# Tokens and context laid out by partition, constants loaded second, the first layer norm in two halves

## The chip, the cores and the metric

The kernel runs on all eight cores of one Trainium2 chip; each core works on one batch element of 512 tokens and nothing passes between them. The metric is device time in microseconds (us) of the slowest core. A core's engines: TensorE (PE; its weight loads are PEld), VectorE (DVE), ScalarE (ACT), GpSimd (POOL) and SyncE (SP), whose queue issues every transfer here.

## The reference

For each core's x [512, 512] and context [512, 512], with sixteen heads of width 64:

```
x = x + tanh(g_xattn) * xattn(layernorm(x), context, context)     # Wq, Wk, Wv, Wo, softmax over 512 keys
x = x + tanh(g_ffn)   * ffn(layernorm(x))
layernorm(x) = (x - mean) / sqrt(var + 1e-5)
ffn: quantised linear 512 -> 2048 (weights to -1, 0, 1, activations to int8 steps), depthwise conv over 3 tokens, silu, quantised linear 2048 -> 512
```

Everything is float32.

## The kernel before

Every engine's program is written out by hand; semaphores are the only order between engines. A float32 matmul of the attention is made of three matmuls on split operands: a high part (a cast to a shorter float32 form, ScalarE) and a low part (operand minus high part, GpSimd or VectorE), and then high x high, low x high and high x low. So each operand needs both parts: tokens xnH, xnL; context ctH, ctL; weights wKH, wKL and so on.

The tokens are four tiles of 128 rows (`x_sb[:, t]`, t = 0 to 3), the context, already transposed, four chunks of 128 features (`ct_raw[:, c]`). The start of the kernel, which the change touches, goes like this.

- SP (lines 353 to 370) issues the tokens in two halves, the context's first half, the first weight (`load_block(0)`, K of pair 0), the constants (identity matrix, biases, gates; one transfer of 113 KB), the context's second half, and the weights and pieces behind them. The stage buffers are four; `load_block(i)` from i = 4 on waits for the low part of block i - 4.
- VectorE (lines 691 to 711) takes the statistics of all four token tiles, aggregates them, adds epsilon (`var_eps`), makes the low part of context chunk 0, waits for the power, normalises the four tiles into `xn_in`, and then takes the low parts of the four transposed token tiles, of K, Q and V.
- GpSimd (lines 409 to 416) raises `var_eps` to -1/2 (`rstd`), makes the low parts of context chunks 1, 2 and 3, and then of the first weight blocks: K 0, Q 0 and two halves of V 0 (`split_low`). Its queue is strictly in order.
- ScalarE (lines 516 to 533) casts context chunks 0 and 1, the first weight (`split_high(0)`), chunks 2 and 3, scales a bias, which needs the constants, casts the four transposed token tiles (`high_part("X", t)`), and the weights Q and V.
- TensorE (lines 947 to 957) runs 24 matmuls on ones to get warm, waits for the constants, transposes each token tile by the identity, and then runs `project_first("K")`: four matmuls that wait one by one for the high parts of the context, four that wait for all four low parts (`ct_low`), four that wait for the low part of the weight. Then `project_first("Q")` the same way, `project("V", 0)` with 24 matmuls of 256 columns, and the first scores.

After that come 32 steps of the attention and the feed-forward part, which the change leaves as they are.

Of the kernel before, what the change touches and what calls it, by code (L numbers as in the profile page):

```python
# [15 lines left out]
P = 128  # L16
ALU = mybir.AluOpType
ACT = mybir.ActivationFunctionType
F32 = mybir.dt.float32
# [4 lines left out]
NCORES = 8  # L24
S, D = 512, 512
H, DK = 16, 64
HD = H * DK
F = 2048
DC, TC = D // P, S // P
# [4 lines left out]
LN_EPS, QUANT_EPS = 1e-5, 1e-5  # L34
# [124 lines left out]
def wait_apart(eng, sem, value):  # L159

    eng.wait_ge(sem, value)
    eng.nop(nofuse=True)
# [15 lines left out]
def gated_cross_attention_block(nc, x, ctx_t, wq, wk, wv, wo, w1, w2, consts_dram, ident16_in, out):  # L178
    with ExitStack() as stack:
# [17 lines left out]
        x_sb = sb("x_sb", [P, TC, D], F32)  # L197
        cH, cL = sb("cH", [P, NP, S], F32R), sb("cL", [P, NP, S], F32R)
        acts = sb("acts", [P, 4, DC, S], F32R)
        ctH, ctL, xnH, xnL = (acts[:, i] for i in range(4))  # L200
# [4 lines left out]
        consts = sb("consts", [P, sum(CONSTS.values())], F32)  # L205
# [130 lines left out]
        @block.sync  # L336
        def _(sp):
            def load_block(i):

                wait(sp, weight_low, i + 1 - STAGES)  # L340
                sp.dma_start(stage[:, i % STAGES], block_dram(i)).then_inc(stage_in[i % STAGES], 16)

            def load_piece(g):

                if g >= PREP_STAGES:
                    sp.wait_ge(*piece_used(g - PREP_STAGES))
                w, _, j = PIECES[g]
                src = w1[:, j * 512:(j + 1) * 512] if w == "w1" else w2[:, j]
                sp.dma_start(prep[:, g % PREP_STAGES], src).then_inc(prep_in[g % PREP_STAGES], 16)

            half_x = x.rearrange("t p d -> p t d")
            half_ct = ctx_t.rearrange("c p s -> p c s")
            sp.dma_start(x_sb[:, 0:2], half_x[:, 0:2]).then_inc(x_in[0], 16)
            sp.dma_start(x_sb[:, 2:4], half_x[:, 2:4]).then_inc(x_in[1], 16)
            sp.dma_start(ct_raw[:, 0:2], half_ct[:, 0:2]).then_inc(ct_in[0], 16)
            load_block(0)
            sp.dma_start(consts[:], consts_dram).then_inc(consts_in, 16)
            sp.dma_start(ct_raw[:, 2:4], half_ct[:, 2:4]).then_inc(ct_in[1], 16)
            load_block(1)
            load_block(2)  # L360
            load_block(3)
            for g in range(PREP_STAGES):
                load_piece(g)
            sp.dma_start(ident16[:], ident16_in).then_inc(ident16_in_sb, 16)
            load_block(4)
            load_block(5)
            load_block(6)
            load_block(7)
            load_block(8)
            for g in PIECES_AT[-1]:  # L370
                load_piece(g + PREP_STAGES)
            for u in range(UNITS):

                for i in SPLITS.get(u - 2, ()) if u > 1 else ():
                    if i + STAGES < len(BLOCKS):
                        load_block(i + STAGES)
                for g in PIECES_AT[u - 1] if u > 0 else ():
                    if g + PREP_STAGES < len(PIECES):
                        load_piece(g + PREP_STAGES)

            sp.wait_ge(pv_done, H)
            sp.wait_ge(c_low, NP)
            sp.wait_ge(w1_ready, W1_PIECES)
            for i in range(4):
                n = W2_PIECES // 4
                sp.dma_start(w2_stage[:, i * n:(i + 1) * n], w2[:, i * n:(i + 1) * n]).then_inc(w2_in[i], 16)
            for t in range(TC):
                sp.wait_ge(out_done, t + 1)
                sp.dma_start(out[t], act_out[:, OUT_AT + t]).then_inc(stored, 16)
            sp.wait_ge(stored, 16 * TC)  # L390

        @block.gpsimd
        def _(pool):
# [13 lines left out]


            pool.wait_ge(half_set, 2)
            pool.wait_ge(var_done, 1)  # L410
            pool.tensor_tensor(rstd[:], var_eps[:], minus_half[:], ALU.pow).then_inc(rstd_done, 1)
            for c in range(1, DC):
                context_tokens_low(c)
            split_low(0)
            for i in SPLITS[-1][1:]:
# [73 lines left out]
        def _(act):  # L489
            def split_high(i):  # L490
                act.wait_ge(stage_in[i % STAGES], 16 * (i // STAGES + 1))

                wait(act, task_done, last_reader(i))
                act.copy(block_parts(i)[0], stage[:, i % STAGES]).then_inc(weight_high, 1)

            def high_part(kind, which):
                n = nth(kind, which)
                act.wait_ge(task_done, n)
                acc = task_bank(n)
                if kind == "X":  # L500
                    act.copy(xnH[:, :, which * P:(which + 1) * P], acc.rearrange("p (c q) -> p c q", c=DC)).then_inc(task_high, 1)
                elif kind == "V":
                    free_v(act, which)
                    act.copy(v_part(which, 0), acc.rearrange("p (t h d) -> p t h d", t=2, h=4)).then_inc(task_high, 1)  # L504
                else:
                    free_pair(act, which)
                    dst, bias = (qH, bq8) if kind == "Q" else (kH, bk_sb)
                    act.activation(dst[:, which % 2], acc, ACT.Identity, bias=bias[:, which:which + 1]).then_inc(task_high, 1)
# [4 lines left out]
                act.wait_ge(prep_in[g % PREP_STAGES], 16 * (g // PREP_STAGES + 1))  # L513
                act.activation(prep[:, g % PREP_STAGES], prep[:, g % PREP_STAGES], ACT.Abs, accum_out=abs_sum[:, ("w1", "w2").index(w), j:j + 1]).then_inc(summed, 1)  # L514

            for c in range(DC):
                if c == 2:
                    split_high(0)
                act.wait_ge(ct_in[c // 2], 16)
                act.copy(ctH[:, c], ct_raw[:, c]).then_inc(ct_high, 1)  # L520
            act.wait_ge(consts_in, 16)
            act.mul(bq8[:], bq_sb, float(DK) ** -0.5).then_inc(bias_scaled, 1)
            for t in range(TC):
                high_part("X", t)
                if t == 0:
                    split_high(1)
            act.activation(tanh_gates[:], gates, ACT.Tanh).then_inc(gates_done, 1)
            split_high(2)
            split_high(3)
# [121 lines left out]
        def _(dve):  # L651
# [21 lines left out]
            def low_part(kind, which):  # L673
                n = nth(kind, which)
                dve.wait_ge(task_high, n)
                acc = task_bank(n)
                if kind == "X":
                    cols = slice(which * P, (which + 1) * P)
                    dve.tensor_tensor(xnL[:, :, cols], acc.rearrange("p (c q) -> p c q", c=DC), xnH[:, :, cols].bitcast(F32),
                                      ALU.subtract).then_inc(task_low, 1)  # L680
                elif kind == "V":
                    for t in range(2):
                        src = acc[:, t * 4 * DK:(t + 1) * 4 * DK].rearrange("p (h d) -> p h d", h=4)
                        ins = dve.tensor_tensor(v_part(which, 1)[:, t], src, v_part(which, 0)[:, t].bitcast(F32), ALU.subtract)  # L684
                    ins.then_inc(task_low, 1)
                else:
                    (high, low), bias = ((qH, qL), bq8) if kind == "Q" else ((kH, kL), bk_sb)
                    a = which % 2
                    dve.scalar_tensor_tensor(low[:, a], acc, bias[:, which:which + 1], high[:, a].bitcast(F32), ALU.add, ALU.subtract).then_inc(task_low, 1)

            for t in range(TC):
                dve.wait_ge(x_in[t // 2], 16)
                ins = dve.bn_stats(stats[:, t], x_sb[:, t])
            ins.then_inc(stats_done, 1)
            wait_apart(dve, stats_done, 1)
            for t in range(TC):
                ins = dve.bn_aggr(mean_var[:, t], stats[:, t])
            ins.then_inc(mean_done, 1)
            dve.wait_ge(mean_done, 1)
            dve.tensor_scalar(var_eps[:], mean_var[:, :, 1], LN_EPS, float(DK), ALU.add, ALU.mult).then_inc(var_done, 1)  # L700

            dve.wait_ge(ct_high, 1)
            dve.tensor_tensor(ctL[:, 0], ct_raw[:, 0], ctH[:, 0].bitcast(F32), ALU.subtract).then_inc(ct_low, 1)
            dve.wait_ge(rstd_done, 1)
            for t in range(TC):
                dve.tensor_scalar(xn_in[:, t], x_sb[:, t], mean_var[:, t, 0:1], rstd[:, t:t + 1], ALU.subtract, ALU.mult).then_inc(xn_done, 1)  # L706
            for t in range(TC):
                low_part("X", t)
            low_part("K", 0)
            low_part("Q", 0)  # L710
            low_part("V", 0)
# [38 lines left out]
            def split_high(i):  # L750

                dve.wait_ge(stage_in[i % STAGES], 16 * (i // STAGES + 1))

                dve.wait_ge(task_done, last_reader(i))
                dve.wait_ge(weight_high, i)
                dve.tensor_copy(block_parts(i)[0], stage[:, i % STAGES]).then_inc(weight_high, 1)
# [398 lines left out]
```

## Time and profile before

| | |
|---|---|
| time, three runs | 298.94, 301.76, 320.47 us; median 301.76 us |
| span of the profiled execution, slowest core (7) | 297.0 us |
| spans of the eight cores in it | 292.6 to 297.0 us |
| busy, core 7 | PE 249.2 (84%), PEld 188.8, DVE 212.7, ACT 194.4, POOL 164.3 us |
| first scores start, cores 0 to 7 | 24.0 to 27.7 us |

The span runs from a core's first to its last instruction; the time of a run is longer, since it holds what lies around it. A row of the chain of waits gives a start, a duration and what the end of the kernel hung on then. A row of the timeline gives an engine's work in order of time, and in brackets how long the engine had been idle and what released it.

### The profile page before, as it was taken

How to read it: one execution, taken by the hardware profiler on the slowest of the kernel's cores; microseconds unless marked ns; L12 is line 12 of the kernel's file. 1: busy time of each engine (PE TensorE's matmuls, PEld its weight loads, DVE VectorE, ACT ScalarE, POOL GpSimd, SP SyncE). 2: the span in 40 equal slices, each digit the busy share in tenths (PEclk: the TensorE clock that was granted, in tenths of full speed). 3: DMA queues.
4: the chain of work that ended last, by engine and by line, in shares of the span. 5: the costliest groups of instructions: out<-in, count | busy, mean ns of one | idle time of the engine just before them, and what ended most of it. 6: DMA issues, size and time to landing. Idle time of an engine off the chain costs nothing.

```text
span 297.0 us, 4195 instructions; the slowest of 8 cores (292.6 to 297.0 us)
## 1 busy us (share of the span) xinstructions
PE 249.2 (84%) x1348; PEld 188.8 (64%) x1348; DVE 212.7 (72%) x365; ACT 194.4 (65%) x418; POOL 164.3 (55%) x189
## 2 busy tenths in 40 slices
PE   8399875999999999999999749768992967745895
PEld 8278564879778788797787637556871334424342
DVE  1663344486757787999899898952777499998854
ACT  1352767498998878988888855632087587861370
POOL 0391417233836546859476389841389399780460
PEclk9869996899999999999999998959998697985599
DMA  7964042712452204436445253200690000000003
GB/s 149 311 195 108 12 130 46 203 43 68 141 175 76 71 0 128 153 114 211 129 134 163 73 149 96 75 0 3 211 339 18 0 2 0 0 1 0 2 0 141
DMA packets 14070, 28.74 MB, mean 97 GB/s; under 512 B 1632, under 2 KB 1760, under 8 KB 13536
## 3 DMA queue, kind: packets, MB, share of 16 engines
q1 hardware_dynamic: 14048, 28.47, 31.4%
q8 instruction: 11, 0.18, 0.3%
q14 instruction: 11, 0.09, 0.1%
HBM read 27.41 MB, written 1.05 MB: 96 GB/s over the span
## 4 chain that ended last, share of the span: by engine, by line
PE 55%; DVE 19%; DMA 10%; POOL 6%; ACT 5%; issue 4%; SPq 1%; DVEq 0%; POOLq 0%; ACTq 0%
PE banks L926 12%; PE banks L919 9%; PE banks L970 8%; PE banks L979 7%; PE banks L1099 6%; DMA act_out<-in_w 4%; PE banks L990 4%; PE banks L991 4%; DVE conv L853 3%; DVE chunk_max L862 3%; DMA x_sb<-in_x 3%; DMA stage<-in_wo 3%; DVE hidden L846 2%; PE banks L944 2%; DVE probs L706 2%
## 5 line engine op out<-in xcount | busy, mean ns | idle before, releaser
L422 POOL TENSOR_SCALAR probs<-probs,inv_sum 128x512 f32<-128x512 f32 x64 | 44.5, 708 | 69.3 <-DVE inv_sum L721 69.2
L542 ACT ACTIVATE probs<-banks,neg_max 128x512 f32<-128x512 f32 x64 | 43.7, 691 | 13.3 <-DVE neg_max L716 13.0
L979 PE MATMUL banks<-consts,probs 128*128 128x128 f32 x256 | 36.1, 284 | 12.7 <-DVE ptL L726 9.2
L726 DVE TENSOR_TENSOR ptL<-banks,ptH 128x512 fp32r<-128x512 f32 x64 | 41.1, 682 | 3.1 <-ACT ptH L550 2.6
L979 PEld LDWEIGHTS banks<-consts,probs 128*128 128x128 f32 x256 | 30.6, 146 | 18.1 <-POOL probs L422 10.7
L716 DVE TENSOR_REDUCE neg_max<-banks 128x2 f32<-128x1024 f32 x32 | 38.8, 1214 | 4.0 <-PE banks L970 3.9
L550 ACT CAST ptH<-banks 128x512 fp32r<-128x512 f32 x64 | 34.5, 590 | 10.1 <-PE banks L979 10.0
L990 PE MATMUL banks<-ptH,vHL 128*128 128x512 f32 x64 | 27.9, 436 | 0.9 <-DVE context L734 0.8
L991 PE MATMUL banks<-ptL,vHL 128*128 128x512 f32 x64 | 26.8, 419 | 0.0
L919 PE MATMUL banks<-wVH,acts 128*128 128x256 f32 x128 | 25.5, 299 | 0.6 <-POOL wVL L402 0.3
L1088 PE MATMUL banks<-xqT,w1q 128*128 128x512 bf16 x64 | 19.0, 436 | 7.3 <-DVE hidden L846 7.1
L919 PEld LDWEIGHTS banks<-wVH,acts 128*128 128x128 f32 x128 | 21.1, 201 | 1.7 <-issue 1.1
L480 POOL TENSOR_TENSOR conv<-conv,left_tap 128x512 f32<-128x512 f32 x14 | 20.1, 1448 | 3.5 <-ACT conv L629 2.9
L998 PE MATMUL banks<-acts,cH 128*128 128x512 f32 x64 | 20.9, 395 | 0.0
L926 PE MATMUL banks<-acts,wQH 128*128 128x512 f32 x56 | 19.4, 408 | 1.7 <-ACT vHL L504 1.5
L514 ACT ACTIVATE prep<-prep 128x512 f32<-128x512 f32 x32 | 20.4, 638 | 0.0
L926 PE MATMUL banks<-acts,wKH 128*128 128x512 f32 x56 | 19.5, 410 | 0.0
L684 DVE TENSOR_TENSOR vHL<-banks,vHL 128x256 fp32r<-128x256 f32 x16 | 6.0, 420 | 18.5 <-ACT vHL L504 18.5
L853 DVE SCALAR_TENSOR_TENSOR conv<-hidden,consts,conv 128x512 f32<-128x512 f32 x18 | 18.6, 1040 | 0.7 <-POOL conv L480 0.7
L919 PE MATMUL banks<-wVL,acts 128*128 128x256 f32 x64 | 18.7, 292 | 0.0
L734 DVE SCALAR_TENSOR_TENSOR context<-banks,consts,low_rows 64x512 f32<-64x512 f32 x16 | 11.8, 739 | 8.8 <-ACT low_rows L555 8.6
L1099 PE MATMUL banks<-w2q,act_q 128*128 128x512 bf16 x64 | 16.9, 433 | 1.4 <-DVE act_q L887 1.4
(127 smaller groups left out, 594.1 us busy)
## 6 DMA issues: line engine op xcount, KB each, us to landing
prep<-in_w SPq DMA_DIRECT2D x48, 256.0 KB, 3.2
act_out<-in_w SPq DMA_DIRECT2D x4, 1024.0 KB, 11.6
stage<-in_wk SPq DMA_DIRECT2D x8, 256.0 KB, 2.6
stage<-in_wq SPq DMA_DIRECT2D x8, 256.0 KB, 2.8
stage<-in_wv SPq DMA_DIRECT2D x8, 256.0 KB, 4.1
stage<-in_wo SPq DMA_DIRECT2D x8, 256.0 KB, 3.3
x_sb<-in_x SPq DMA_DIRECT2D x2, 512.0 KB, 6.7
ct_raw<-in_ctx_t SPq DMA_DIRECT2D x2, 512.0 KB, 9.6
```

The lines of the kernel that those rows point to most:

```text
L422: pool.tensor_scalar(tile, tile, inv_sum[:, u % 2, q:q + 1], 1.0, ALU.mult, ALU.mult).then_inc(probs_done, 1)
L542: act.activation(probs[:, u % 2, q], scores[:, u % 2, q], ACT.Exp, bias=neg_max[:, u % 2, q:q + 1], accum_out=row_sum[:, u % 2, q:q + 1]). ...
L550: act.copy(pt_tile(ptH, u, q), turned[:, q]).then_inc(pt_high, 1)
L716: dve.tensor_reduce(neg_max[:, u % 2], scores[:, u % 2], AX_X, ALU.max, negate=True).then_inc(max_done, 1)
L726: dve.tensor_tensor(pt_tile(ptL, u, q), turned[:, q], pt_tile(ptH, u, q).bitcast(F32), ALU.subtract).then_inc(pt_low, 1)
L853: ins = dve.scalar_tensor_tensor(conv[:, f % CONV_BUFS], hidden[:, f % HIDDEN_BUFS, j:S + j], taps[:, f, j:j + 1], conv[:, f % CONV_BUFS], ...
L919: mm = pe.matmul(acc[:, i * 4 * DK:(i + 1) * 4 * DK], a[:, c, t * P:(t + 1) * P], b[:, c], start=(n == 0), stop=(n == 3 * DC - 1))
L926: mm = pe.matmul(acc, a[:, c], b[:, c], start=(n == 0), stop=(n == 3 * DC - 1))
L979: mm = pe.transpose(turned[:, q, c], probs[:, u % 2, q, c * P:(c + 1) * P], ident)
L990: pe.matmul(head_out, v, ptH[:, c, h % 2], start=(c == 0), stop=False)
L991: mm = pe.matmul(head_out, v, ptL[:, c, h % 2], start=False, stop=(c == TC - 1))
L1099: return pe.matmul(token_acc[t], act_q[:, f, t * P:(t + 1) * P], w2q[:, f], start=(f == 0), stop=(f == FC - 1))
```

## The change

Tokens and context are stored in memory by partition: each partition's two tiles (or chunks) of a half lie side by side. The constants' transfer is issued second. VectorE does the first layer norm for tiles 0 and 1 and then for tiles 2 and 3, and GpSimd raises to the power twice, two columns each. ScalarE casts per half: two token tiles, two context chunks, one weight. The context's low parts are shared out anew: VectorE 0 and 2, GpSimd 1 and 3 (before: 0, and 1 to 3).

```diff
-            half_x = x.rearrange("t p d -> p t d")
-            half_ct = ctx_t.rearrange("c p s -> p c s")
-            sp.dma_start(x_sb[:, 0:2], half_x[:, 0:2]).then_inc(x_in[0], 16)
-            sp.dma_start(x_sb[:, 2:4], half_x[:, 2:4]).then_inc(x_in[1], 16)
-            sp.dma_start(ct_raw[:, 0:2], half_ct[:, 0:2]).then_inc(ct_in[0], 16)
+            sp.dma_start(x_sb[:, 0:2], x[:, 0:2]).then_inc(x_in[0], 16)
+            sp.dma_start(consts[:], consts_dram).then_inc(consts_in, 16)
+            sp.dma_start(x_sb[:, 2:4], x[:, 2:4]).then_inc(x_in[1], 16)
+            sp.dma_start(ct_raw[:, 0:2], ctx_t[:, 0:2]).then_inc(ct_in[0], 16)
             load_block(0)
-            sp.dma_start(consts[:], consts_dram).then_inc(consts_in, 16)
-            sp.dma_start(ct_raw[:, 2:4], half_ct[:, 2:4]).then_inc(ct_in[1], 16)
+            sp.dma_start(ct_raw[:, 2:4], ctx_t[:, 2:4]).then_inc(ct_in[1], 16)
...
             pool.wait_ge(half_set, 2)
-            pool.wait_ge(var_done, 1)
-            pool.tensor_tensor(rstd[:], var_eps[:], minus_half[:], ALU.pow).then_inc(rstd_done, 1)
-            for c in range(1, DC):
+            for half in range(2):
+                ts = slice(2 * half, 2 * half + 2)
+                pool.wait_ge(var_done, half + 1)
+                pool.tensor_tensor(rstd[:, ts], var_eps[:, ts], minus_half[:, ts], ALU.pow).then_inc(rstd_done, 1)
+            for c in (1, 3):
                 context_tokens_low(c)
             split_low(0)
...
-            for c in range(DC):
-                if c == 2:
-                    split_high(0)
-                act.wait_ge(ct_in[c // 2], 16)
-                act.copy(ctH[:, c], ct_raw[:, c]).then_inc(ct_high, 1)
             act.wait_ge(consts_in, 16)
             act.mul(bq8[:], bq_sb, float(DK) ** -0.5).then_inc(bias_scaled, 1)
-            for t in range(TC):
-                high_part("X", t)
-                if t == 0:
-                    split_high(1)
+            for half in range(2):
+                high_part("X", 2 * half)
+                high_part("X", 2 * half + 1)
+                for c in (2 * half, 2 * half + 1):
+                    act.wait_ge(ct_in[half], 16)
+                    act.copy(ctH[:, c], ct_raw[:, c]).then_inc(ct_high, 1)
+                split_high(half)
...
+            def context_tokens_low(c):
+                dve.wait_ge(ct_high, c + 1)
+                dve.tensor_tensor(ctL[:, c], ct_raw[:, c], ctH[:, c].bitcast(F32), ALU.subtract).then_inc(ct_low, 1)
+
+            def spread_of(half):
+
+                ts = slice(2 * half, 2 * half + 2)
+                dve.wait_ge(x_in[half], 16)
+                for t in range(2 * half, 2 * half + 2):
+                    ins = dve.bn_stats(stats[:, t], x_sb[:, t])
+                ins.then_inc(stats_done, 1)
+                wait_apart(dve, stats_done, half + 1)
+                for t in range(2 * half, 2 * half + 2):
+                    ins = dve.bn_aggr(mean_var[:, t], stats[:, t])
+                ins.then_inc(mean_done, 1)
+                dve.wait_ge(mean_done, half + 1)
+                dve.tensor_scalar(var_eps[:, ts], mean_var[:, ts, 1], LN_EPS, float(DK), ALU.add, ALU.mult).then_inc(var_done, 1)
+
+            def normalise_tokens(half):
+                wait_apart(dve, rstd_done, half + 1)
+                for t in range(2 * half, 2 * half + 2):
+                    dve.tensor_scalar(xn_in[:, t], x_sb[:, t], mean_var[:, t, 0:1], rstd[:, t:t + 1], ALU.subtract, ALU.mult).then_inc(xn_done, 1)
+
+            spread_of(0)
+            normalise_tokens(0)
+            spread_of(1)
+            low_part("X", 0)
+            low_part("X", 1)
+            normalise_tokens(1)
+            context_tokens_low(0)
+            low_part("X", 2)
+            low_part("X", 3)
+            context_tokens_low(2)
             low_part("K", 0)
...
-    tokens = np.ascontiguousarray(x).reshape(NCORES, TC, P, D)
-    contexts = laid(ctx_1024, (NCORES, S, DC, P), 0, 2, 3, 1)
+    tokens = laid(x, (NCORES, TC, P, D), 0, 2, 1, 3)
+    contexts = laid(ctx_1024, (NCORES, S, DC, P), 0, 3, 2, 1)
```

## Rows read from the trace of the kernel before

**Rows 1.** The page: shares of the chain that ended last

```profile
PE 55%; DVE 19%; DMA 10%; POOL 6%; ACT 5%; issue 4%; SPq 1%; DVEq 0%; POOLq 0%; ACTq 0%
```

**Rows 2.** The chain of waits of core 7: start us, us, what

```profile
1.22 8.16 DMA x_sb<-in_x
...
9.40 1.30 DVE stats L693 x2
...
10.80 0.39 DVE mean_var L697 x4
...
11.54 1.04 POOL rstd L411
...
12.60 4.77 DVE probs L706 x4
...
24.79 2.88 PE banks L919 x24
27.66 1.60 PE banks L970 x8
```

**Rows 3.** Spans and granted clock of cores

```profile
core 0: 296.4 us, clock 0.907
core 1: 292.6 us, clock 0.923
core 2: 296.1 us, clock 0.907
...
core 7: 297.0 us, clock 0.913
```

**Rows 4.** The chain of waits of core 0

```profile
26.57 1.61 PE banks L970 x10
```

**Rows 5.** The chain of waits of core 2

```profile
24.80 1.61 PE banks L970 x12
```

**Rows 6.** The chain of waits of core 1

```profile
24.01 1.60 PE banks L970 x12
```

**Rows 7.** Timeline of VectorE, first statistics: cores 7, 0 and 2 in turn

```profile
5.91 1.29 DVE L693 BATCH_NORM_STATS2 stats<-x_sb 128x6 f32<-128x512 f32 x2 [5.91 <-DMA x_sb<-in_x]
...
6.93 2.52 DVE L693 BATCH_NORM_STATS2 stats<-x_sb 128x6 f32<-128x512 f32 x4 [6.93 <-DMA x_sb<-in_x]
...
5.74 1.29 DVE L693 BATCH_NORM_STATS2 stats<-x_sb 128x6 f32<-128x512 f32 x2 [5.74 <-DMA x_sb<-in_x]
```

**Rows 8.** Line 706, core 7: ns min/median/max, first and last start

```profile
L706 DVE TENSOR_SCALAR probs<-x_sb,mean_var,rstd x4: 535/1482/1489, 12.6 to 15.9; 128x512 f32<-128x512 f32 x4
```

**Rows 9.** Line 446, the power on one column, core 7

```profile
L446 POOL TENSOR_TENSOR rstd<-var_eps,minus_half x4: 547/638/790, 211.1 to 224.1; 128x1 f32<-128x1 f32 x4
```

**Rows 10.** Timeline of GpSimd, core 7

```profile
12.54 1.26 POOL L406 TENSOR_TENSOR acts<-ct_raw,acts 128x512 fp32r<-128x512 f32 x1
...
17.03 1.46 POOL L402 TENSOR_TENSOR wKL<-stage,wKH 128x512 fp32r<-128x512 f32 x1
```

**Rows 11.** Timeline of ScalarE, core 7

```profile
11.06 1.14 ACT L520 CAST acts<-ct_raw 128x512 fp32r<-128x512 f32 x2 [9.06 <-DMA ct_raw<-in_ctx_t]
...
13.69 1.14 ACT L520 CAST acts<-ct_raw 128x512 fp32r<-128x512 f32 x2 [0.97 <-DMA ct_raw<-in_ctx_t]
...
18.57 0.59 ACT L501 CAST acts<-banks 128x512 fp32r<-128x512 f32 x1 [0.83 <-PE banks L912]
```

**Rows 12.** Stretches of core 7: busy by engine, clock, DMA share, GB/s

```profile
12.00:14.00 2.00, 0.00 (x0) 0.00 (x0) 1.80 (x2) 1.03 (x3) 1.80 (x2) 0.75 0.98 326
18.00:20.00 2.00, 2.00 (x8) 1.67 (x7) 1.84 (x3) 1.44 (x4) 1.90 (x3) 0.54 0.36 68
219.00:222.00 3.00, 3.00 (x17) 2.29 (x15) 1.32 (x5) 2.74 (x5) 2.74 (x5) 1.00 1.01 421
```

**Rows 13.** Timeline of TensorE, core 7

```profile
18.18 2.86 PE L944 MATMUL banks<-acts,wKH 128*128 128x512 f32 x8
...
21.82 2.03 PE L944 MATMUL banks<-acts,wQH 128*128 128x512 f32 x8
```

More of the change, by code:

```diff
@@ L689, in low_part @@
                     dve.scalar_tensor_tensor(low[:, a], acc, bias[:, which:which + 1], high[:, a].bitcast(F32), ALU.add, ALU.subtract).then_inc(task_low, 1)
[L691 to L706, printed above, removed]
@@ L707, in _ @@
-            for t in range(TC):
-                low_part("X", t)
+            def context_tokens_low(c):
[13 more added lines that the diff above has]
+                dve.tensor_scalar(var_eps[:, ts], mean_var[:, ts, 1], LN_EPS, float(DK), ALU.add, ALU.mult).then_inc(var_done, 1)
```

## The prediction

> **What bounds the kernel now.** I read the views in this order. First the page: the chain that ended last is 55% TensorE, 19% VectorE and 10% DMA [rows 1]; an even share tells little of the start. Then the chain of waits of core 7, the slowest core, because the change touches only the first 25 us and the question is what is late there. Read it downwards: the second half of the tokens lands at 9.38 (1.22 + 8.16), then VectorE's statistics, the small steps, POOL's power at 11.54, the four normalised tiles from 12.60 to 17.37, 24 matmuls of V from 24.79, the first scores at 27.66 [rows 2]; between them lie K's and Q's, from 18.18 [rows 13]. So the start is a serial chain behind the tokens, and the weights and the context are off it.
>
> Third, does a microsecond won or lost there reach the end? The cores answer that. Their spans are 296.4, 292.6, 296.1 and 297.0 us for cores 0, 1, 2 and 7 [rows 3]; their first scores start at 26.57, 24.01, 24.80 and 27.66 [rows 2, 4, 5, 6]. Core 7 starts 3.65 us after core 1 and ends 4.4 us later. Core 0 starts 2.56 later and ends 3.8 later. Core 2 (0.79 and 3.5) lies off this line. I therefore pass the start through at 1 to 1.
>
> **The change part by part, on core 7.** *Layout and order of transfers.* The tokens' and the context's halves go as one run of 4 KB per partition, not two of 2 KB. Constants (113 KB) are issued second, ahead of the second half of the tokens. Price of the latter: at least 113 KB at the 326 GB/s of 12 to 14 us [rows 12], 0.35 us; at most at the pace of the tokens' own second half, 512 KB between 5.91 and 9.38 [rows 2, 7], 0.77 us. I take 0.45, as other transfers ran in that interval too. What it buys: the identity is there for the first transposes, which now come near 9 us; before, they waited for VectorE's first tile (12.60 + 1.48) anyway. Larger runs: w2's, 8 KB each, came at 421 GB/s [rows 12] against 326; that would save 0.4 us on 512 KB. A loss I exclude, as the same bytes go in half as many runs; the bounds are 0 and 0.4 us, and I take 0.05, near zero: the tokens came far slower than 326, so something other than the size of a run set their pace. The second half then lands at about 9.8.
>
> On the size of a run, the Trainium skill (DMA: Bandwidth & Descriptors, Specifications) puts line rate at runs of 512 B and more, so by it both layouts are alike and the saving is nothing; the rows differ by the factor 1.3 between 2 and 8 KB, though under other load.
>
> *First half of the layer norm alone.* It starts at 5.91, where the first two tiles' statistics stood before [rows 7], and ends at 7.20. From the end of the last statistics (10.69) to the first normalised tile (12.60) it took 1.91 us before [rows 2]. Two aggregates fewer take off 0.19 (half of 0.39). The power ran 1.04 us on four columns [rows 2] and 0.55 to 0.79 on one [rows 9]; two columns lie between, 0.71 by a straight line, so 0.32 less. A no-op is added, 0.05. Sum 1.45: the first tile starts at 8.65. Its price: the normalisation takes 0.54 us when POOL is idle and 1.48 when not (the least and the median of four) [rows 8]; the first, at 12.60, lies beside POOL's 1.26 us subtraction that began at 12.54, and ends 0.28 after that one's end [rows 2, 8, 10]. For the first half POOL now has nothing but its wait for the second variance, so two tiles take about 1.0, end 9.65. Four tiles before took 4.77.
>
> That VectorE waits here is also what the Trainium skill states (GPSIMD Engine Reference, Key points): GpSimd shares its SBUF interfaces with VectorE, and they contend where VectorE uses two ports. By this rule as by the row, each tile that meets a subtraction pays about 0.9 us.
>
> *Second half.* VectorE starts it at 9.8, when the data is there (not at 9.65). Statistics to 11.1, variance 0.5 later 11.6, power 11.8 to 12.5. POOL then starts its first context subtraction at once (ScalarE's first two context casts, 1.14 us from 11.06 before [rows 11], are done by then even if they come 0.3 later) and is busy to 13.8. VectorE does the low parts of tiles 0 and 1 to 12.95 (2 x 0.67) and runs into it: tile 2 ends at 14.1 and tile 3 at 14.55. TensorE's last token tile is so ready at 14.6 where it was 17.37: 2.8 us earlier. This is the gain of the edit.
>
> *What waits next.* In the new order ScalarE casts context chunks 2 and 3 only after token tiles 2 and 3, although their data is there at 13.69 [rows 11]. From the last tile's end to ScalarE's cast of it took 1.2 us before (17.37 to 18.57) [rows 2, 11]: so 15.75, its end 16.35, two context casts of 1.14 in all [rows 11] to 17.5. They were done at 14.83 before: 2.7 us later. Behind them on POOL's queue stand context chunk 3 and all four low halves of the first weights, each 1.26 to 1.46 us [rows 10]; I take 1.28. POOL is idle from 13.8 to 17.55. Then chunk 3 ends 18.85, K's low half 20.15 (before: 18.49), Q's 21.45, V's two 24.0. Q's twelve matmuls took 2.97 before (21.82 to 24.79), 0.247 each, so K's last four, which read its low half, began at 20.83; now they cannot before 20.2. Behind them come 4 x 0.247, Q's 2.97 and V's 2.88: 21.2, 24.15 (V's weights are there at 24.0), 27.0 against 27.66. So at full clock core 7 gains 0.6 of the 2.8 us; the rest goes into POOL's idle time. SP is not touched by this beyond the reload of the first stage buffer, 1.7 us later, for a weight that ScalarE splits after 25 us.
>
> *The clock.* TensorE had a mean clock of 0.75 at 12 to 14 us and 0.54 at 18 to 20, so full again from about 19.84 [rows 12]: after an idle stretch that holds all of 12 to 14 us it fell to the 1.2 GHz level, and returned only after the transposes and the first matmuls had kept it busy. K's twelve matmuls took 3.64 (18.18 to 21.82) where Q's took 2.97 [rows 13]; 1.66 us of them lay in the low level, the other 1.98 hold eight at full level, so four took 1.66: 0.415 each, +0.17. With the change TensorE has two tiles at 9.2 to 10.5 and then idles to 14.1, does two tiles and four matmuls, and waits again from 18 to 18.85. I expect the low level to last through K's eight last matmuls and some of Q's. Of 8 to 10 low ones the price is 1.4 to 1.7, of which 0.4 lie under the wait for K's low half; the bounds are 0 and 3.0 (all twenty of K's last eight and Q's, 20 x 0.17 - 0.4). I take +1.2.
>
> *The other cores.* What matters is the slowest core after. Core 7 gains most, as its second half was latest. On the others the first half's whole path, 3.7 us (1.29 + 1.45 + 1.0), sets the start of the second. From there to the first scores is 27.0 - 9.8 = 17.2 at full clock. Core 0: 6.93 + 3.7 + 17.2 = 27.8 against 26.57, **+1.2**. Core 2: 5.74 + 3.7 + 17.2 = 26.6 against 24.80, **+1.8** [rows 4, 5, 7]. With +1.2 for the clock: +2.4 and +3.0. Spans: core 7 296.4 to 297.6, core 0 297.6 to 298.8, core 2 297.9 to 299.1. The slowest is 298.4, inside, with a little off for earlier landings: **+1.4 us** on 297.0.
>
> **The rivals.**
> 1. *Forecast: the order of ScalarE and POOL gives the gain back*, +0.5 to +2.5 us, middle +1.4, a time of 302.5 (below). For it: the queue behind the context casts as worked out.
> 2. *The early start wins.* The larger runs and the free first tiles help every core, the clock returns before K's last pass. Core 7 then gives -0.6, and 0.4 to 0.9 more if its two halves land earlier: -1.5, a span of 295.5 and a time of 297.4 to 300.3. Against it: cores 0 and 2 have +1.2 and +1.8 at full clock, and it needs their first half to land 2 to 3 us earlier (from the 3.65 us between cores 1 and 7 such a spread can be had).
> 3. *It is hidden anyway.* Later waits take the difference up: 0 +- 0.5, a time between 298.9 and 301.8. Core 2 speaks for it: its start was 2.9 us ahead of core 7's and brought 0.9.
> 4. *Slower through the clock.* The low level lasts through K, Q and into V: K's last eight and Q's twelve are +3.0 over the sums at full clock: core 0 +4.2 (300.6), core 2 +4.8 (300.9), and V's 24 of half the columns, at half the price, add up to 2, of which I take a quarter: 301.4, +4.4, a time of 306. It decides from the point where TensorE is still at 1.2 GHz when Q's low pass begins (about 23 us). For it: four isolated bursts in place of one steady run. Against: Q alone keeps TensorE without a gap.
> The Trainium skill (TensorE: Matmul & The Clock Gate, What's actually happening) tells that the throttled level is the default and sustained activity releases it; by it the gaps speak for rival 4.
>
> **How the numbers follow.** The profiled span is 297.0; the three runs have 298.94 lowest and 301.76 as median. 298.4 becomes 303.2 above the median's distance (4.76) and 300.3 above the lowest's (1.94). I lean to the median: **302.5 us**. Chances: forecast 0.45, rival 2 0.25, rival 3 0.12, rival 4 0.18. Range: from rival 2 at its middle between the two distances (297.4 and 300.3, so 298.9, taken down to 298.5) to rival 4 with core 2's whole price (301.4 + 4.76 = 306.2, rounded to 306.5). A measurement of this kernel can tell about 2% from no change, here 6 us, or 295.7 and 307.8. Only the tail of rival 2 with a low median lies under it, 0.04, and only the tail of rival 4 above, 0.05; the same: 0.91.
>
> **What would show it.** Right, if in the new profile: VectorE's first two normalised tiles take about 0.54 us each and the third over 1.2; ScalarE casts context chunk 2 directly behind token tile 3; POOL idles some 3 to 4 us, released by that cast, between its two context chunks; the start of the low pass of K is released by POOL; the first scores start 1 to 3 us later on most cores and not on core 7; the low clock reaches past K. Wrong, if the casts of chunks 2 and 3 come before 15 us, if the tokens' first half lands at about 4 us on all cores, or if the span doesn't follow the first scores from core to core.

## The result and the profile after

The changed kernel takes 301.34 us (median of 20 runs, 299.87 to 302.26), the kernel before 299.51 us (median of 20). The ratio is 1.0076, 95% interval 1.0058 to 1.0094: slower by 2.3 us, inside 2%, and clear of noise. The profiled execution's slowest core spans 299.6 us against 297.0 [rows 3]. In some executions of the kernel before, 320.47 us among them, the cores of one die ran at a lower clock; the ratio and the 2.3 us leave these out, its median does not.

The spans of the cores, for [rows 3]:

```profile
core 0: 299.6 us, clock 0.897
core 1: 299.0 us, clock 0.896
core 2: 296.1 us, clock 0.912
...
core 7: 297.5 us, clock 0.912
```

The chain of waits of core 0, now the slowest (start us, us, what); for [rows 2] and [rows 4]:

```profile
0.72 5.46 DMA x_sb<-in_x
...
9.04 1.00 DVE probs L710 x2
10.05 1.21 DVE stats L698 x2
...
12.90 1.95 DVE probs L710 x2
...
14.90 1.13 PE banks L925 x4
...
16.06 0.59 ACT acts L501
16.64 1.04 ACT acts L523 x2
...
17.75 1.35 POOL acts L404
...
19.15 6.50 PE banks L957 x20
25.65 2.88 PE banks L932 x24
28.53 1.58 PE banks L983 x11
```

Before, this chain went from the transposes straight to K's matmuls (core 0 before):

```profile
13.39 3.65 PE banks L912 x16
17.04 6.66 PE banks L944 x24
```

Now three more links stand between 16.0 and 19.1: ScalarE's cast of token tile 3, its two context casts, and GpSimd's context chunk 3. The last token tile is transposed by 16.0 (before 17.0), but K's second pass, which needs all four low parts of the context, begins at 19.15. In this profile GpSimd's chunk 3 releases it on all eight cores. The first scores start at 28.5 where they started at 26.5.

The queues of GpSimd and VectorE on the same core, for [rows 8, 10, 11]:

```profile
8.21 0.72 POOL L411 TENSOR_TENSOR rstd<-var_eps,minus_half 128x2 f32<-128x2 f32 x1 [7.22 <-DVE var_eps L705]
9.04 1.00 DVE L710 TENSOR_SCALAR probs<-x_sb,mean_var,rstd 128x512 f32<-128x512 f32 x2 [0.98 <-POOL rstd L411]
12.90 1.94 DVE L710 TENSOR_SCALAR probs<-x_sb,mean_var,rstd 128x512 f32<-128x512 f32 x2
13.01 1.55 POOL L404 TENSOR_TENSOR acts<-ct_raw,acts 128x512 fp32r<-128x512 f32 x1 [0.43 <-ACT acts L523]
16.54 1.14 ACT L523 CAST acts<-ct_raw 128x512 fp32r<-128x512 f32 x2
17.75 1.34 POOL L404 TENSOR_TENSOR acts<-ct_raw,acts 128x512 fp32r<-128x512 f32 x1 [3.19 <-ACT acts L523]
19.05 1.28 POOL L400 TENSOR_TENSOR wKL<-stage,wKH 128x512 fp32r<-128x512 f32 x1
20.29 1.28 POOL L400 TENSOR_TENSOR wQL<-stage,wQH 128x512 fp32r<-128x512 f32 x1
21.53 2.52 POOL L400 TENSOR_TENSOR wVL<-stage,wVH 128x512 fp32r<-128x512 f32 x2
```

The first two tiles are normalised in 1.00 us, the next two in 1.94, because they meet GpSimd's subtraction. GpSimd then stands idle for 3.19 us, until ScalarE's cast; four weight parts are queued behind.

Stretches of core 0 (busy us of PE, PEld, DVE, ACT and POOL, then clock, DMA share, GB/s), for [rows 12]; before, core 0 was back at 1.00 from 20 us and at 0.69 in 18 to 20:

```profile
16.00:18.00 2.00, 1.66 (x5) 0.71 (x3) 1.34 (x3) 1.94 (x4) 0.24 (x1) 0.50 0.86 320
18.00:20.00 2.00, 1.37 (x4) 0.77 (x4) 0.00 (x0) 1.33 (x4) 2.00 (x2) 0.50 0.39 143
20.00:22.00 2.00, 2.00 (x6) 1.52 (x6) 0.00 (x0) 0.00 (x0) 2.00 (x3) 0.50 0.28 57
22.00:24.00 2.00, 2.00 (x9) 1.63 (x8) 0.41 (x1) 0.69 (x1) 2.00 (x2) 0.85 0.77 203
```

TensorE is at 1.2 GHz until 22.6. In the first 30 us the low level lasts 9.8 us in the mean of the cores, against 5.1 before. Six matmuls pass in 20 to 22 us where ten did before.

### The profile page after: what moved, and what is told of

The parts are those of the page before. It is cut to its first block, busy times and chain, and to the rows that moved or that the text cites. A ratio compares the mean times of both kernels' runs of the same rounds, so it can differ in the third digit from the quotient of the medians.

```text
span 299.6 us, 4196 instructions; the slowest of 8 cores (295.8 to 299.6 us)
## 1 busy us (share of the span) xinstructions
PE 251.1 (84%) x1344; PEld 189.8 (63%) x1348; DVE 210.2 (70%) x367; ACT 194.6 (65%) x418; POOL 163.0 (54%) x189
## 4 chain that ended last, share of the span: by engine, by line
PE 60%; DVE 19%; DMA 5%; ACT 5%; POOL 5%; issue 5%; SPq 0%; DVEq 0%; POOLq 0%; ACTq 0%
PE banks L939 12%; PE banks L932 9%; PE banks L983 7%; PE banks L992 7%; PE banks L1011 6%; PE banks L1112 6%; PE banks L1003 4%; PE banks L1004 4%; DMA stage<-in_wo 3%; DVE conv L866 3%; DVE chunk_max L875 3%; DVE hidden L859 2%; PE banks L957 2%; DMA x_sb<-in_x 2%; DVE neg_max L729 2%
## 5 line engine op out<-in xcount | busy, mean ns | idle before, releaser
L540 ACT ACTIVATE probs<-banks,neg_max 128x512 f32<-128x512 f32 x64 | 43.6, 690 | 13.0 <-DVE neg_max L729 12.8
L932 PE MATMUL banks<-wVH,acts 128*128 128x256 f32 x128 | 26.1, 304 | 1.3 <-POOL wVL L400 1.0
L1101 PE MATMUL banks<-xqT,w1q 128*128 128x512 bf16 x61 | 18.3, 435 | 8.0 <-DVE hidden L859 7.4
L932 PE MATMUL banks<-wVL,acts 128*128 128x256 f32 x64 | 19.1, 298 | 0.0
```

The lines of the kernel that those rows point to most:

```text
L540: act.activation(probs[:, u % 2, q], scores[:, u % 2, q], ACT.Exp, bias=neg_max[:, u % 2, q:q + 1], accum_out=row_sum[:, u % 2, q:q + 1]). ...
L932: mm = pe.matmul(acc[:, i * 4 * DK:(i + 1) * 4 * DK], a[:, c, t * P:(t + 1) * P], b[:, c], start=(n == 0), stop=(n == 3 * DC - 1))
```

## The experiments

Every run is timed against the kernel before on the same chip. Besides the ratio, two numbers come from the one profiled execution of each kernel: when the first scores start (mean of the eight cores) and how long TensorE was at its low level in the first 30 us (mean).

| kernel | ratio, 95% interval | first scores, us | low level, us |
|---|---|---|---|
| before | 1 | 25.4 | 5.1 |
| changed | 1.0076 (1.0058 to 1.0094) | 28.1 | 9.8 |
| casts_first | 1.0062 (1.0029 to 1.0095) | 27.8 | 7.7 |
| loads_only | 1.0119 (1.0054 to 1.0185) | 28.2 | 8.5 |
| order_only | 1.0123 (1.0091 to 1.0155) | 30.4 | 12.8 |
| filled | 1.0035 (1.0001 to 1.0068) | 26.8 | 0.4 |
| old_layout | 1.0059 (1.0033 to 1.0084) | 28.0 | 8.1 |
| half_blocks | 1.0048 (1.0024 to 1.0072) | 27.2 | 7.3 |
| before_filled | 0.9980 (0.9949 to 1.0012) | 24.9 | 0.9 |
| best1 | 1.0045 (1.0023 to 1.0067) | 26.7 | 1.7 |
| dve_low_early | 0.9948 (0.9916 to 0.9980) | 24.9 | 0.4 |
| pool_takes_2 | 0.9968 (0.9939 to 0.9996) | 25.4 | 1.3 |
| consts_third | 0.9936 (0.9906 to 0.9967) | 24.4 | 0.0 |
| no_filling | 0.9996 (0.9956 to 1.0037) | 25.6 | 5.5 |

**casts_first.** The changed kernel, with ScalarE's context casts moved:

```diff
-            for half in range(2):
-                high_part("X", 2 * half)
-                high_part("X", 2 * half + 1)
-                for c in (2 * half, 2 * half + 1):
-                    act.wait_ge(ct_in[half], 16)
-                    act.copy(ctH[:, c], ct_raw[:, c]).then_inc(ct_high, 1)
-                split_high(half)
+            high_part("X", 0)
+            high_part("X", 1)
+            context_high_pair(0)
+            split_high(0)
+            context_high_pair(1)
+            high_part("X", 2)
+            high_part("X", 3)
+            split_high(1)
```

> The changed kernel, but ScalarE casts context chunks 2 and 3 ahead of token tiles 2 and 3. Theory Q (the queues: the casts of chunks 2 and 3 hold back GpSimd's chunk 3 and K's low half): on core 0 chunk 3's cast ends with the data (landing 15.1 + 1.2 = 16.3, not 17.7), on cores whose data lands at 13 to 14 near 15; K's low half 1.4 to 2.2 us earlier, first scores 1.0 to 2.0 us earlier, ratio to the kernel before about 1.002. Theory C (the clock alone: TensorE's bursts leave it at 1.2 GHz to 22.6 us): the matmuls come earlier but stay slow, at most 0.5 us, ratio 1.006 or more. Theory L (the transfers are what is late): as the changed kernel, 1.0076.

Measured 1.0062, not the 1.002 of theory Q; in the mean the first scores come 0.3 us earlier, as theory C allows. The cores split in two groups. Where the context's second half landed by 13.9 us (cores 0, 2, 4, 6) the first scores start at 25.1 to 26.7, 1.1 to 2.5 us earlier than on the same cores in the changed kernel. Where it landed at 14.9 to 15.8 (1, 3, 5, 7) they start at 28.5 to 30.5, no earlier or up to 2.4 later: now the token tiles wait behind the casts. And on all eight cores K's second pass now waits for VectorE, whose low part of context chunk 2 stands behind those of token tiles 2 and 3: 0.3 to 1.7 us on the first four cores, 2.3 to 2.6 on the others. The chain of core 7 has the landing, the casts and both of VectorE's steps:

```profile
3.03 12.20 DMA ct_raw<-in_ctx_t
...
15.25 1.14 ACT acts L521 x2
16.39 0.49 ACT acts L501
...
16.91 1.29 DVE acts L683 x2
18.20 1.34 DVE acts L697
...
19.58 7.42 PE banks L963 x20
```

So behind the casts lay a second queue. No theory had counted it, nor what late landings do to the token tiles.

**loads_only.** The kernel before, with the layout and the constants' place alone:

```diff
-            sp.dma_start(x_sb[:, 0:2], half_x[:, 0:2]).then_inc(x_in[0], 16)
-            sp.dma_start(x_sb[:, 2:4], half_x[:, 2:4]).then_inc(x_in[1], 16)
-            sp.dma_start(ct_raw[:, 0:2], half_ct[:, 0:2]).then_inc(ct_in[0], 16)
+            sp.dma_start(x_sb[:, 0:2], x[:, 0:2]).then_inc(x_in[0], 16)
+            sp.dma_start(consts[:], consts_dram).then_inc(consts_in, 16)
+            sp.dma_start(x_sb[:, 2:4], x[:, 2:4]).then_inc(x_in[1], 16)
+            sp.dma_start(ct_raw[:, 0:2], ctx_t[:, 0:2]).then_inc(ct_in[0], 16)
```

> The kernel before with only the new layout of tokens and context and the constants issued second. Theory L: it carries the loss, ratio 1.005 or more, the tokens' second half or the context over 1 us later. Theories Q and C: ratio 0.999 to 1.002, the constants near 6 us instead of 10 to 12, the second half later by at most 0.5 us, low clock 3.4 to 6.8 us long as before.

Theory L alone had this one right: 1.0119, and the first scores 2.8 us later. In the mean of the cores the tokens' second half lands at 8.5 (before 7.8) and the context's halves at 11.5 and 14.0 (before 9.4 and 12.9). The layout and the constants' place are both in it; old_layout, below, parts them. Core 0 shows the late tokens in its chain of waits:

```profile
1.63 8.21 DMA x_sb<-in_x
...
19.21 1.12 PE banks L910 x4
20.33 6.95 PE banks L942 x24
27.28 2.88 PE banks L917 x24
30.16 0.89 PE banks L968 x5
```

**order_only.** The changed kernel with the old layout and the old place of the constants (the diff above, the other way round).

> The changed kernel with the old layout and the constants back behind the first weight. Theory L: the loss is gone, ratio about 1.000. Theories Q and C: the constants land at 10 to 12 us, the first transposes wait for them, tiles 0 and 1 come 1.5 to 2.5 us later and with them everything that ScalarE does in that order; ratio 1.008 to 1.014, slower than the changed kernel.

As Q and C said: 1.0123. The constants land at 10.5 to 13.0, the first transposes wait for them, and all that ScalarE does behind comes late. The engines' new order needs the early constants. So neither half of the change alone did better than both together (1.0119 and 1.0123 against 1.0076; the interval of loads_only overlaps that of the changed kernel).

**filled.** The changed kernel, in which TensorE does work the reference does not need:

```diff
+            def keep_busy(n):
+                for _ in range(n):
+                    pe.matmul(banks[:, 0, 0:P], ones[:], ones[:], start=True, stop=True)
...
             for t in range(TC):
                 project("X", t)
+                if t == 1:
+                    keep_busy(10)
...
+                    if i == 1 and kind == "K":
+                        keep_busy(4)
```

> The changed kernel with 10 matmuls on ones (into a bank that the scores use later) behind token tile 1 and 4 more behind K's first pass, so that TensorE doesn't stand idle; these are work that the reference does not need. Theory C: the low stretch from about 12 to 22 us is gone or falls to 3.4 us, K's and Q's matmuls run at 0.22 to 0.25 us, first scores 1.3 to 2.5 us earlier, ratio 1.000 to 1.003. Theory Q: the clock is restored too, but K's last pass cannot start before GpSimd's low half (about 20.3), so first scores at 27.2 on core 0 (1.3 earlier), ratio 1.003 to 1.005. Theory L: 1.0076.

The low level is gone on seven cores, and the first scores come 1.2 us earlier in the mean. The ratio, 1.0035, lies in theory Q's range, but its interval holds theory C's too. What speaks for the queue is that K's last pass begins at 19.77 on core 0, as GpSimd ends the low half it needs (18.43 + 1.28). Core 0's stretches, its TensorE and that row of GpSimd:

```profile
18.00:20.00 2.00, 1.81 (x9) 1.10 (x8) 0.00 (x0) 0.59 (x2) 2.00 (x3) 1.00 0.61 207
20.00:22.00 2.00, 2.00 (x10) 1.59 (x10) 0.27 (x1) 0.69 (x1) 2.00 (x2) 1.00 0.50 124
```

```profile
18.53 1.20 PE L963 MATMUL banks<-acts,wKH 128*128 128x512 f32 x4
19.77 1.20 PE L963 MATMUL banks<-acts,wKL 128*128 128x512 f32 x4
20.81 2.03 PE L963 MATMUL banks<-acts,wQH 128*128 128x512 f32 x8
...
18.43 1.28 POOL L400 TENSOR_TENSOR wKL<-stage,wKH 128x512 fp32r<-128x512 f32 x1
```

In the changed kernel K's low four began at 21.03 and Q at 22.68, 1.65 us later; here 1.04 lie between. With the clock held in both (filled 26.8, before_filled below 24.9) 1.9 of the 2.7 us of later first scores are still there: queues and landings, not the clock.

**old_layout and half_blocks.** The changed kernel with 2 KB runs again, and with each half in one block. In the changed layout the four tiles of a partition fill 8 KB, of which each half takes 4; here tokens and context change alike:

```diff
+            half_x = x.rearrange("t p d -> p t d")
+            sp.dma_start(x_sb[:, 0:2], half_x[:, 0:2]).then_inc(x_in[0], 16)
...
+    tokens = np.ascontiguousarray(x).reshape(NCORES, TC, P, D)
```

```diff
+            sp.dma_start(x_sb[:, 0:2], x[0]).then_inc(x_in[0], 16)
...
+    tokens = laid(x, (NCORES, 2, 2, P, D), 0, 1, 3, 2, 4)
+    contexts = laid(ctx_1024, (NCORES, S, 2, 2, P), 0, 2, 4, 3, 1)
```

> The changed kernel with the old layout (runs of 2 KB), the constants still second. In the four kernels with the new layout the context's first half lands near 11.4 to 11.9 us in the mean of the cores, in the two with the old one at 9.4 to 9.9. Theory L2 (the layout itself slows the early transfers): the first half of the context at 9.8, its second half a microsecond earlier, the data rate at 6 to 10 us 260 GB/s or more (new layout: 178 to 226); ratio 1.003 to 1.006, since ScalarE's order still holds the casts back. Theory O (the constants ahead of the tokens do it): landings and ratio as in the changed kernel.

> The changed kernel with each half of tokens and context in one block of memory, in which a partition's two tiles lie side by side: runs of 4 KB as in the change, but neighbouring partitions' runs join without a hole. Theory P (the size of a run is what slows): landings as in the changed kernel, context at 11.4 and 14.1 us. Theory H (the holes between the runs slow): landings as with the old layout, 9.8 and 13, 260 GB/s or more at 6 to 10 us.

Both bring the context's halves in at 10.7 to 10.8 and 13.2 to 13.4, where the changed kernel and the three others with its layout have 11.4 to 11.9 and 14.0 to 14.4. The rate between 6 and 10 us, mean of the cores, is 293 and 262 GB/s; with the changed layout it is 178 to 226 in four profiles. It is not every core: in those four profiles 12 of 32 cores have 124 to 152 GB/s (in casts_first just the four cores with the late landings), and no core of the ten others has less than 215. So runs of 4 KB are not slow by themselves; with 4 KB holes between them some cores came at half the rate. For runs of 4 KB without holes that rests on the one profile of half_blocks. Core 2, one of the slow ones, in 6 to 10 us: the changed kernel, then half_blocks.

```profile
6.00:10.00 4.00, 3.58 (x31) 3.18 (x29) 2.28 (x7) 0.81 (x2) 0.72 (x1) 1.00 0.93 152
```

```profile
6.00:10.00 4.00, 3.23 (x30) 2.99 (x28) 2.42 (x7) 1.07 (x2) 0.72 (x1) 1.00 0.85 279
```

The share of the DMA engines' time is much the same (0.93, 0.85), the bytes are not: each piece takes longer. What remains between 9.4 to 9.9 (constants late) and 10.7 goes with the constants' place. So does all of the tokens' delay: their second half lands at 7.8 us in order_only and at 8.9 in old_layout, which differ in the constants' place alone. In time the two kernels are not clearly better than the changed one (1.0059 and 1.0048, with overlapping intervals), and old_layout's first scores are the same: in the changed order the casts come later than the data anyway.

**before_filled.** The kernel before with `WAKE = 34` in place of 24.

> The kernel before with 34 warming matmuls in place of 24, so that TensorE stands idle 0 to 2 us instead of 3 to 5 before the first transposes. Theory C: the kernel before pays for the clock too; its low stretch (3.4 to 6.8 us) disappears, the transposes and K's first matmuls run at full clock, first scores 0.5 to 1.2 us earlier, ratio 0.996 to 0.999. If the clock costs nothing there: 1.000.

The low level falls from 5.1 to 0.9 us, the first scores start 0.5 us earlier, and the ratio is 0.9980: the right way and size, but its interval holds 1, so in the time it isn't shown.

**best1.** old_layout with casts_first and the ten filling matmuls of filled.

> The changed kernel with the old layout, the casts of context chunks 2 and 3 ahead of token tiles 2 and 3, and 10 filling matmuls behind token tile 1. If the loss has the three parts (queues, clock, layout) as theory Q, C and L2 say together: first scores at 23 to 25 us, ratio 0.994 to 0.999. If the first layer norm by halves brings nothing at all: 1.000 to 1.003.

A miss: 1.0045. The clock was full on five cores and the casts early, yet K's second pass began at 19.15 on core 7. As in casts_first, VectorE releases it on all eight cores, here after 1.9 to 3.0 us, and VectorE's and GpSimd's rows of core 7 say why:

```profile
19.15 1.20 PE L971 MATMUL banks<-acts,wKH 128*128 128x512 f32 x4 [3.01 <-DVE acts L699]
```

```profile
16.11 1.28 DVE L685 TENSOR_TENSOR acts<-banks,acts 128x512 fp32r<-128x512 f32 x2
17.29 1.26 POOL L402 TENSOR_TENSOR wQL<-stage,wQH 128x512 fp32r<-128x512 f32 x1
17.31 1.78 DVE L699 TENSOR_TENSOR acts<-ct_raw,acts 128x512 fp32r<-128x512 f32 x1
```

The low part of context chunk 2 is the last thing on VectorE's list. It takes 0.68 us alone (changed kernel, core 0) and 1.78 beside GpSimd's subtraction of 1.26; the low parts of the token tiles, which read PSUM and one tile of SBUF, are not slowed (1.28 for two). The new share of the low parts becomes the bound as soon as the casts are no longer.

**dve_low_early, pool_takes_2, consts_third.** Two cures of that, on best1, and one more on the first:

```diff
             context_tokens_low(0)
+            context_tokens_low(2)
             low_part("X", 2)
             low_part("X", 3)
-            context_tokens_low(2)
```

```diff
-            for c in (1, 3):
+            for c in (1, 2, 3):
                 context_tokens_low(c)
```

```diff
-            sp.dma_start(consts[:], consts_dram).then_inc(consts_in, 16)
             sp.dma_start(x_sb[:, 2:4], half_x[:, 2:4]).then_inc(x_in[1], 16)
+            sp.dma_start(consts[:], consts_dram).then_inc(consts_in, 16)
```

> The kernel of run best1 (old layout, casts first, 10 filling matmuls behind token tile 1), with VectorE taking the low part of context chunk 2 directly behind that of chunk 0, ahead of token tiles 2 and 3. In best1 K's second pass waited on core 7 for VectorE's chunk 2 (17.31 + 1.78, beside GpSimd's weights) to 19.1. Theory S (what is left of the loss is the new share of the context's low parts): K's second pass starts near 16.5 to 17, first scores 1.5 to 2.5 us earlier than in best1 (mean of the cores near 24.8, not 26.5), ratio 0.996 to 1.001. Theory N (the remainder lies after the start): ratio as best1, 1.0045, whatever the first scores do.

> The kernel of run best1, with context chunk 2's low part given back to GpSimd (VectorE 0, GpSimd 1, 2 and 3, as in the kernel before). Theory S: VectorE no longer collides; GpSimd has 1.27 us more ahead of K's low half, about 17.9 on core 7; first scores near 25 to 25.5 in the mean, ratio 0.998 to 1.002. If a subtraction on VectorE is the better place in any order: first scores as in best1 or later, 1.0045 or more.

> The kernel of run dve_low_early with the constants issued third, behind both halves of the tokens. In the runs with the constants second the tokens' second half lands near 8.9 us in the mean, with them fourth or later at 7.7 to 7.8. Theory O (their 904-byte pieces hold back what is behind): second half near 7.9, constants 8.5 to 9, the first transposes still not late on most cores; first scores 0.2 to 0.6 us earlier than in dve_low_early, ratio lower by 0.001 to 0.002. If the first half's chain (3.7 us behind its landing) sets the second half anyway: no difference.

The first scores are as theory S and O say, the first two ratios a little below their ranges: 0.9948 with first scores at 24.9, 0.9968 with 25.4, 0.9936 with 24.4 and the tokens' second half at 7.5 us in place of 8.7. All three beat both kernels, the second only just. Between the three the intervals overlap, so what the constants' place is worth in time is not shown. The one line moved on VectorE is worth 1.8 us of the start and 0.010 of the ratio against best1, whose interval lies wholly above; 0.010 is 2.9 us, and where the rest comes from is open.

**no_filling.** dve_low_early without its ten matmuls.

> The kernel of run dve_low_early without its 10 filling matmuls. Theory C (the clock has a price of its own, also where nothing else waits): the low stretch of 3.4 to 10 us is back on most cores, K's and Q's matmuls slower, first scores 0.7 to 1.8 us later than the 24.92 of dve_low_early in the mean, ratio 0.997 to 1.002. If the queues and the layout alone carried the loss: first scores within 0.3 us, ratio as dve_low_early, 0.9948.

0.9996, first scores at 25.6, low level 5.5 us. The clock has a price of its own, 0.7 us of the start in the mean of one profile each; in the ratio the intervals overlap. The halves of the layer norm, with these queues mended but without filling, give the kernel before back, within 0.4%, and no more. Against old_layout this run differs in the two orders alone, ScalarE's casts and VectorE's chunk 2: first scores 28.0 to 25.6, low level 8.1 to 5.5, ratio 1.0059 to 0.9996 (the intervals just touch). By the middle values that is the whole of old_layout's loss. With the clock held in both, dve_low_early (0.9948) and before_filled (0.9980) overlap too, so a gain of the halves over the kernel before is not shown.

## Why the prediction was right, and where it wasn't

- *Direction and mechanism.* Forecast was a small loss by the order of ScalarE and GpSimd (chance 0.45), +1.4 us; measured +2.3 (1.0076). 301.34 lies in the range, 298.5 to 306.5. Each link of the queue is in the chain of core 0, and no_filling against old_layout shows what the orders cost: 2.4 us of the start. But ScalarE's order alone, the one that the prediction priced, gave back only 0.3 (casts_first).
- *First half.* Forecast: two tiles in about 1.0 us, the second half started 3.7 us behind the landing, power 0.71. Measured on core 0: 1.00, 3.75 (6.21 to 9.96), 0.72.
- *Second half and queue.* Forecast from the start of the second half at 9.8: tiles done at 14.55, casts to 17.5, chunk 3 to 18.85, K's low half 20.15. Core 0 started at 9.96 and has 14.85, 17.68, 19.1, 20.33. GpSimd's idle time was forecast as 3.75 us and was 3.19.
- *The clock.* Forecast: the low level lasts past K, +1.2 us. Core 0 has it to 22.6, a matmul at 0.41 to 0.47 us; the run filled gives 1.2 back in the mean. Twenty matmuls from 19.15 took 6.50 us on core 0, where 0.247 each would be 4.94. The size was right. The sentence of the Trainium skill on the clock (TensorE: Matmul & The Clock Gate, What's actually happening) says that the throttled state is the default and activity releases it. The trace agrees: on seven cores the level stayed low through the bursts from 14 to 18 us and rose at 22.0 to 23.5, when K's second pass (from 17.8 to 19.4 on) and what follows had run without a gap.
- *The cores.* First scores on core 0 forecast 27.8 at full clock, 29.0 with the clock's share; measured 28.5, with a landing 0.7 us earlier. On core 7 forecast between -0.7 and +0.5, measured +1.4, with the low level to 23.5. Its second half started at 10.0, near the forecast 9.8, but by luck: the data was there at 8.05, and the path of the first half set the start. The forecast named core 2 as the slowest, 297.9 to 299.1; its first scores came 2.9 later and its span stayed 296.1. In the 20 executions core 0 is slowest in six, cores 3, 5 and 7 in four each: which core it is in one of them is chance.
- *The step that failed: the layout's price.* "A loss I exclude, as the same bytes go in half as many runs", bounds 0 and 0.4 us of gain. The context's halves land 2.0 and 1.2 us later in the mean; 0.7 of each is the layout's (against old_layout), the rest goes with the constants' place. I looked at the size of a run and not at what lies between two of them. The Trainium skill puts line rate at 512 B and more (DMA: Bandwidth & Descriptors, Specifications). Runs of 2 and 4 KB are both above it, and yet the changed layout came at 178 to 226 GB/s and old_layout at 293: the measurement decides. In the changed kernel this is mostly covered, because ScalarE's order asks for the context later than it lands, so the sum came out right without it; in loads_only, where it isn't covered, layout and constants' place together cost 0.0119.
- *A term mis-sized: the constants ahead of the tokens.* Forecast 0.45 us, at most 0.77. In the two pairs that differ in their place alone the tokens' second half lands 1.2 us later (7.8 to 8.9, order_only to old_layout; 7.5 to 8.7, consts_third to dve_low_early). In the changed kernel the path of the first half set the start of the second on five cores, and only on 2, 5 and 6 did VectorE wait for the data, 0.6 to 0.9 us.
- *What was seen too small.* "The rest goes into POOL's idle time" named one queue. Behind it stood a second one, VectorE's list with context chunk 2 at its end, which no step priced. It did not bind in the changed kernel, and did at once in casts_first, where the casts no longer covered it. It is one reason why moving the casts alone gave so little; the late landings on four cores are the other.
- *The baseline.* I leaned to the first median (301.76) and so put the time 4.1 us above the slowest core's span. In the runs whose core spans are listed it is 1.7 to 1.9 us above it each time, so 298.4 meant 300.2. That 302.5 still came within 1.2 us is luck: the change cost 0.9 us more than forecast, and the baseline was taken 2.3 us too high.
- *Rival 3* (hidden) falls: the first scores moved by 2.7 us and the time by 2.3, and in casts_first first scores of 25.1 to 30.5 went with spans of 294.0 to 299.8. That bears out the step of 1 to 1, in the mean if not on each core. *Rival 2* falls. *Rival 4's* price was too high: the low level ended on core 0 as Q's matmuls began, on core 3, the latest, 2.1 us after.

## What to carry to other kernels

When a stage is started earlier by halves, write down for every in-order queue what now stands behind the second half: here the tokens were ready sooner by a microsecond or more, and two casts, five subtractions and 20 matmuls were placed behind them. Work whose data lands early belongs ahead of what waits for the critical chain. And a bound taken away shows the next one, so the order of all queues has to be set together: casts first alone gave 1.0062, with the old layout and the clock held 1.0045, and with one subtraction moved 0.9948.

## What the runs showed of the hardware

- Transfers of 4 KB runs that lie 8 KB apart came at 178 to 226 GB/s between 6 and 10 us (mean of eight cores, all loading; 12 of 32 cores at 124 to 152), the same runs without holes at 262 (one profile), runs of 2 KB without holes at 255 to 293. Why was not tried.
- One transfer of 113 KB in pieces of 904 B, issued ahead of one of 512 KB, put the latter's landing 1.2 us later (7.8 to 8.9 and 7.5 to 8.7 us).
- VectorE's subtraction of two SBUF tiles took 0.68 us alone and 1.78 beside one of GpSimd's of 1.26, whose neighbours stretched to 1.5 to 1.7. The Trainium skill (GPSIMD Engine Reference, Key points) says that the two contend also where a VectorE instruction has two SBUF inputs, and the trace agrees. I had weighed only its other half, the normalisation.
- With ten matmuls on ones in it (2.4 us of otherwise idle time), the gap of 2 to 4 us in TensorE's work no longer brought the low level on most cores: 5.5 us of it became 0.4 from no_filling to dve_low_early, and 9.8 became 0.4 from the changed kernel to filled, with four more behind K's first pass. The first scores came 0.7 and 1.2 us earlier for it.
